# ScalarE makes the attention's edge one-hots and every second low one-hot of the permutation, by abs and relu

### Which function is being tuned?

```python
def mean_layer(xs, src, dst):                    # layer 1
    gathered = xs[src]
    sums = segment_sum(gathered, dst, N_NODES)
    counts = segment_sum(ones(E), dst, N_NODES)
    return sums / maximum(counts, 1.0)[:, None]

def attention_layer(x, edge_index, ...):         # layer 2: i = src, j = dst
    xh = (x @ lin_w.T).reshape(n, h, d)          # h = 4, d = 64
    alpha = a_dst[i] + a_src[j]
    alpha = where(alpha >= 0, alpha, 0.2 * alpha)
    ealpha = exp(alpha)
    denom = segment_sum(ealpha, i, n)
    attn = ealpha / (denom[i] + 1e-09)
    out = segment_sum(attn[:, :, None] * xh[j], i, n)
    ...
```

### What was edited?

In the attention, ScalarE makes the edge one-hots of batch b+1 after the exp of batch b: eight activations give AWAY = |key - iota| (one for each tile, with the key as the bias), and one gives relu(1 - AWAY). The two half one-hots of VectorE go, and its last two additions into the sums follow the weighing directly. In the mean layer, ScalarE makes the low one-hot of every permutation batch that uses buffer 1 in the same way, after its narrowing copy; VectorE keeps those of buffer 0. The keys `lo` are kept in float32 in place of float16.

```diff
-        lo16 = unit(0).bitcast(F16)[:, 0:KP]
+        lo32 = unit(0)
...
+                    def low_hot(k):
+                        b = k * 2 + 1
+                        if not (isinstance(k, int) and k == 0):
+                            act.wait_ge(low_act, k)
+                            act.wait_ge(placed, b - 1)
+                        for u in range(B):
+                            ins = nc.scalar.activation(AWAY[:, u, :], iotaF[:, :], ACT.Abs,
+                                                       bias=lo32[:, bass.ds(b * B + u, 1)], scale=-1.0)
+                        ins.then_inc(away, 1)
+                        act.wait_ge(away, k + 1)
+                        nc.scalar.activation(OHL[:, 1], AWAY[:, :, :], ACT.Relu, bias=1.0,
+                                             scale=-1.0).then_inc(low_act, 1)
+
                     def spreads(j):
                         for q in range(4):
                             for s in range(2):
                                 t = j * 4 + (FIRST + q)
                                 narrow(t * 2 + s, s, t)
+                                low_hot((j * 4 + q) * 2 + s)
...
                     def spread(b, s):
                         ring_free(dve, placed, b)
-                        hot(OHL, s, b, iotaF[:, :], lo16).then_inc(low, 1)
+                        if s == 0:
+                            hot(OHL, s, b, iotaF[:, :], lo32).then_inc(low, 1)
...
-                        hold(pe, "tensor", low, b + 1)
+                        if s == 0:
+                            hold(pe, "tensor", low, half + 1)
+                        else:
+                            hold(pe, "tensor", low_act, half + 1)
...
                 @block.scalar
                 def _(act):
+                    def one_hot(b, s):
+                        if not (isinstance(b, int) and b == 0):
+                            act.wait_ge(oh_ready, b)
+                        for u in range(B):
+                            ins = nc.scalar.activation(AWAY[:, u, :], iotaF[:, :], ACT.Abs,
+                                                       bias=by_src_key[:, bass.ds(b * B + u, 1)], scale=-1.0)
+                        ins.then_inc(away, 1)
+                        act.wait_ge(away, b + 1)
+                        if not (isinstance(b, int) and b < 2):
+                            act.wait_ge(agg_done, (b - 1) * B)
+                        nc.scalar.activation(OH[:, s], AWAY[:, :, :], ACT.Relu, bias=1.0, scale=-1.0).then_inc(oh_ready, 1)
+                    one_hot(0, 0)
+
                     def turn(t):
                         for s in range(2):
                             b = t * 2 + s
                             act.wait_ge(al_ready, b + 1)
                             nc.scalar.activation(MSG[:, s, :, H * D:HA], AL[:, s, :, :],
                                                  ACT.Exp).then_inc(exp_ready, 1)
+                            one_hot(b + 1, 1 - s)
...
                             if not first:
-                                dve.wait_ge(agg_done, b * B)
-                            one_hot_half(b + 1, 1 - s, 0)
-                            if not first:
-                                take_sums(b - 1, 6, places)
-                            one_hot_half(b + 1, 1 - s, 1).then_inc(oh_ready, 1)
-                            if not first:
-                                take_sums(b - 1, 7, places)
+                                for u in (6, 7):
+                                    take_sums(b - 1, u, places)
```

More of the change, by code:

```diff
@@ L703, in build @@
             OHH = ph.sb("OHH", [P, B, LB], F16)
+            AWAY = ph.sb("AWAY", [P, B, P], F16)
             MV = ph.sb("MV", [P, 2, B, 2, LB], F16)
@@ L719, in build @@
             low, high, moving = ph.sem("low"), ph.sem("high"), ph.sem("moving")
+            low_act, away = ph.sem("low_act"), ph.sem("away")
             placed, taken = ph.sem("placed"), ph.sem("taken")
@@ L773, in spreads @@
                                 narrow(t * 2 + s, s, t)
+                                low_hot((j * 4 + q) * 2 + s)
                             if q % 2 == 1:
                                 take_block(j * 2 + q // 2, q // 2)
+                    act.wait_ge(seq, 4)
                     spreads(0)
@@ L890, in _ @@
                     link(nc.vector.tensor_scalar(tmp, tmp, 127, None, ALU.bitwise_and))
-                    link(nc.vector.tensor_copy(lo16, tmp))
+                    link(nc.vector.tensor_copy(lo32, tmp))
                     def spreads(t):
@@ L925, in plain, with move @@
                             add(t * 2 + s, s, t)
-                    def move(b, s, k, first, last):
+                    def move(b, s, half, k, first, last):
                         if first and not (isinstance(k, int) and k == 0):
                             pe.wait_ge(rows_ready, k)
-                        hold(pe, "tensor", low, b + 1)
+                        if s == 0:
+                            hold(pe, "tensor", low, half + 1)
+                        else:
+                            hold(pe, "tensor", low_act, half + 1)
                         pe.wait_ge(moving, b + 1)
@@ L966, in spreads @@
                                     at = (q % 2) * 4 + 2 * s + i
-                                    move(k * 8 + at, i, k, at == 0, at == 7)
+                                    move(k * 8 + at, i, k * 4 + at // 2, k, at == 0, at == 7)
                             if q % 2 == 1:
@@ L1296, in build @@
             MSG = ph.sb("MSG", [P, 2, B, HA])
+            AWAY = ph.sb("AWAY", [P, B, P], BF16)
             keys_in = [ph.sem(f"keys_in{s}") for s in range(2)]
@@ L1301, in build @@
             msg_ready, agg_done, added, seq = ph.sem("msg_ready"), ph.sem("agg_done"), ph.sem("added"), ph.sem("seq")
-            part_ready = ph.sem("part_ready")
+            part_ready, away = ph.sem("part_ready"), ph.sem("away")
             sums_bank = [2 + u % 6 for u in range(B)]
@@ L1342, in take_sums @@
                         nc.vector.tensor_tensor(to, to, bank(sums_bank[u])[:, 0:HA], ALU.add).then_inc(added, 1)
[L1344 to L1349, removed]
                     def weigh(s, q):
@@ L1364, in _ @@
                     one_hot_nodes(0)
-                    one_hot_edges(OH, 0, 0, by_src_key).then_inc(oh_ready, 1)
                     def turn(t):
```

### What does the profiler show before the change?

One profiled execution on the slowest core, in us unless ns is written; L12 is line 12 of the kernel. 1 busy time (PEld: TensorE's weight loads), 2 busy tenths in 40 slices (PEclk: granted clock), 3 DMA queues, 4 the chain that ended last, 5 costly groups with the idle time before them and its releaser, 6 DMA issues. The chain is left out here.

```text
span 10706.2 us, 191175 instructions
## 1 busy us (share of the span) xinstructions
PE 6654.8 (62%) x56824; PEld 5643.4 (53%) x56825; DVE 6203.6 (58%) x9514; ACT 1286.0 (12%) x2098; POOL 6561.4 (61%) x6528
## 2 busy tenths in 40 slices
PE   4334444432588888888566666666647777777565
PEld 3334444432455555556455555555526666666465
DVE  4666666514566676665411111116858888888787
ACT  0221111110000000000100000005710000000053
POOL 1777777774477777775277777772007777777500
PEclk5555555555677777777555555555558888888755
DMA  1111111121122222221122333326723333333375
GB/s 30 46 47 46 46 44 46 48 52 30 47 50 49 50 50 49 50 50 34 34 77 77 79 78 77 78 77 181 239 68 105 104 103 104 104 104 103 95 244 154
DMA packets 567272, 842.81 MB, mean 79 GB/s; under 512 B 166266, under 2 KB 228764, under 8 KB 567224
## 3 DMA queue, kind: packets, MB, share of 16 engines
q1 hardware_dynamic: 332296, 514.90, 15.0%
q0 software_dynamic: 234928, 327.28, 14.2%
HBM read 652.22 MB, written 189.42 MB: 79 GB/s over the span
## 5 line engine op out<-in xcount | busy, mean ns | idle before, releaser
L291 POOL DMA_INDIRECT gate_a_G<-gate_table,idx_now x1616 | 1533.5, 949 | 1247.2 <-DVE idx_now L312 727.5
L291 POOL DMA_INDIRECT mean_G<-x_pad,idx_now x1616 | 1758.1, 1088 | 673.5 <-issue 510.3
L291 POOL DMA_INDIRECT attention_G<-att_table,idx_now x1616 | 1670.6, 1034 | 591.9 <-issue 503.4
L291 POOL DMA_INDIRECT edge_a_G<-edge_table,idx_now x1616 | 1535.3, 950 | 766.3 <-issue 471.6
L344 PE MATMUL PS<-mean_G,mean_OH 128*128 128x65 f32 x3232 | 741.6, 421 | 1126.7 <-DMA mean_G<-x_pad,idx_now 1125.0
L1431 PE MATMUL PS<-attention_MSG,attention_OH 128*128 128x260 f32 x3232 | 1213.3, 551 | 364.1 <-DVE parts L1342 363.4
L2050 PEld LDWEIGHTS PS<-parts,gate_a_OHT 128*128 128x128 bf16 x19392 | 1351.2, 112 | 109.8 <-issue 109.8
L312 DVE COPY idx_now<-src_idx 128x8 uint32 (+1 forms) x408 | 72.1, 177 | 2285.4 <-DMA edge_a_G<-edge_table,idx_now 1285.2
L2050 PE MATMUL PS<-parts,gate_a_OHT 128*128 x19392 | 1385.8, 244 | 0.0
L344 PEld LDWEIGHTS PS<-mean_G,mean_OH 128*128 128x128 f32 x3232 | 704.5, 330 | 1177.3 <-issue 1177.3
L1431 PEld LDWEIGHTS PS<-attention_MSG,attention_OH 128*128 128x128 f32 x3232 | 864.7, 282 | 647.4 <-DVE parts L1342 470.1
(11 more groups left out here) (442 smaller groups left out, 8327.3 us busy)
## 6 DMA issues: line engine op xcount, KB each, us to landing
held<-gate_a_HS SPq DMA_DIRECT2D x202, 260.0 KB, 2.4
gate_b_HS<-held SPq DMA_DIRECT2D x202, 260.0 KB, 3.2
attention_KEYS<-key_flat SPq DMA_DIRECT2D x203, 256.0 KB
one_hots<-mean_OHB SPq DMA_DIRECT2D x202, 256.0 KB, 2.1
edge_a_KEYS<-key_flat SPq DMA_DIRECT2D x202, 256.0 KB, 3.8
held<-edge_a_HS SPq DMA_DIRECT2D x202, 256.0 KB, 2.1
edge_b_HS<-held SPq DMA_DIRECT2D x202, 256.0 KB, 3.4
edge_b_OH<-one_hots SPq DMA_DIRECT2D x202, 256.0 KB, 3.3
```

Source lines behind the costliest of these rows:

```text
L291: pool.indirect_dma_start(out=ring(s, u), out_offset=None, in_=table, in_offset=bass.IndirectOffsetOnAxis(ap=idx_now[:, s, u:u + 1], axis= ...
```

### What were the times without the change?

| what | value |
|---|---|
| time, median of 3 | 10706.6 us (10698.0 to 10714.29) |
| profiled execution's own time | 10708.0 us |
| its span | 10706.2 us |
| PE busy | 6654.8 us (62%) |
| DVE busy | 6203.6 us (58%) |
| ACT busy | 1286.0 us (12%) |
| POOL busy | 6561.4 us (61%) |

### What was predicted before the run?

The prediction took GpSimd's gather issue to bound both changed stages. Less holding, 63 us in the attention and 30 us in the mean layer, gave 10707 - 93 = 10614 us, with 8 chances in 10 for 10540 to 10690 us.

### What happened to the run time?

The kernel needs nearly the same time, 0.2% less.

The kernel takes 10686.9 us (median; 10679.1 to 10696.7) against 10709.7 us before (10698.0 to 10716.3): ratio 0.998, 95% interval 0.9971 to 0.9988. That is 23 us less (0.2%), where 93 were forecast.

A forecast was written before the change was run, and what follows sets the result against it.

The forecast's parts named there:

- the holds: GpSimd gathers: an issue starting while VectorE runs a tensor_tensor from SBUF ends 0.82 us after it; undisturbed 0.93 us.
- The bound: Both changed stages: GpSimd's gather issue bounds them; one-hots leaving VectorE are not on the path as work.
- The attention, 0.31 us less holding: Attention: one issue per batch is held 0.31 us by the two removed operations; over 202 batches, 63 us gained.
- The mean layer, "0.3 us less holding": Mean layer: each of 104 batches loses one of seven long operations, estimated 0.3 us less holding, 30 us gained.
- The time: Whole kernel: 10614 us, with 8 chances in 10 of lying between 10540 and 10690 us.
- two terms of the sum: Savings in the whole kernel: 63 us from the attention and 30 us from the mean layer, together 93 us.
- The weaker way out: Both stages: saved holds only fall on remaining products, issues coming every 1.24 us; time unchanged; within 0.2%: 0.10.
- TensorE's slack: Attention: TensorE has slack, busy 409 of 500 us; its sums start 1.4 us earlier, which only adds slack.
- ScalarE's time: Attention: nine new operations, about 3.5 us a batch, fit in 10.8 us, a batch ahead and behind the exp.
- The slower way: ScalarE: table reloads or otherwise late exp, 0.6 us a batch, would give about 10770 us; slower: 0.06.

### Why was the prediction right about the holds and wrong in the mean layer?

**Main cause.** The change gained 23 us and not 93 because its two parts pull against each other. The attention's part gains (44 us when it is the only change), and the mean layer's part loses (35 us when it is the only change). The mean layer loses although the change takes work off VectorE. The issue of the gathers by GpSimd bounds the stage, and a gather takes longer than its 0.94 us (it is held) when, about 0.12 us after its start, VectorE is in an operation with both inputs in SBUF; it then ends 0.82 us after that operation. Without the low one-hot the gather right behind a held one starts just as a product of high one-hot and payload does, 1.23 us long. In the trace of the change 79 of 103 such gathers took 2.0 us, where all 104 took some 1.43 us before; 23 came first and took 0.94 us, and then the gather behind took 1.96 us. The mean's 1616 gathers took 1793.7 us in place of 1758.1.

**The bound: right.** The prediction took GpSimd's gather issue as the bound of both stages and the one-hots' work as off the path. In every trace the stretch followed the gathers' busy time: -54.5 us of it in the attention shortened that stage's stretch by 54.5 us, +35.6 us in the mean lengthened it by 34.7 us, while VectorE's 314 us less work counted for nothing by itself.

**The holds: right.** The prediction read that a gather ends 0.82 us after the VectorE operation that holds it. In the traces of the two kernels and of all five variants of them, gathers behind these operations end 0.81 to 0.83 us after them. The Trainium skill's page "SBUF — State Buffer", section "SBUF: two separate sides", says the same in general: a VectorE operation with two SBUF inputs and a GpSimd operation that reads SBUF (the gather reads its indices, `idx_now`, there) share a port pair under an exclusive lock, which the one that starts first keeps for its whole instruction, while the other waits. The trace agrees for a gather behind a VectorE operation (1.43 us beside a 0.68 us one, 2.00 us beside a 1.23 us one); the other way round it shows far less (last section).

**The attention, 0.31 us less holding in each of 202 batches = 63 us: right in sign, too high.** The gathers' time beyond 0.945 us each fell from 143 to 89 us in the whole change, 0.27 us a batch, and by 43 us when only this part was made. The rate of one hold a batch was read from three batches. In the whole trace of before, the half one-hots hold 154 gathers, for 48 us in all, and 70 of the 202 batches have no such hold.

**The mean layer, "0.3 us less holding" in each of 104 batches, 30 us gained: the step that failed, sign included.** It measured 0.35 us more in each of the 104 batches (752 gathers in the 1100 us between 900 and 2000 us before, 730 after: 11.70 and 12.05 us a batch). The estimate gave each of the seven long operations of a batch its share of the holding, so that one operation fewer meant fewer holds. But where an operation stands decides. The next gather can be held from 1.24 us after the end of the operation that held the last one (0.82 us to that gather's end, 0.30 us of gap, 0.12 us into the next), and VectorE's sequence decides what it meets there. Counted over the whole stage, by which operation ended 0.8 us before a held gather did: before, the products held 206 gathers for 82 us and the high one-hots 112 for 52 us; after, the products held 184 for 155 us, the high one-hots 9 for 2 us, and the mean layer's own one-hots, which had held none, 23 for 23 us. The removed one-hots' holds were few: all low one-hots together held 95 gathers for 31 us before and, with only half of them on VectorE, still 90 for 21 us after. This could have been looked for in the trace of before: 1.24 us after the first product comes the high one-hot, and with the low one-hot gone the sequence moves up until it is the second product. With a useless copy of the one-hot back on VectorE the mean's stretch went back from 2309.8 to 2275.1 us, with half of it to 2222.7 us, below both; with the product cut in two halves it fell to 2211.8 us.

**The time, within the stated 10540 to 10690 us: luck.** 10686.9 us lies 3 us below the upper end, with one of the two terms of the sum wrong in sign.

**The weaker way out, that "the saved holds only fall on the remaining products":** the prediction named it with no change as its outcome. It is what happened in the mean layer, and it went beyond no change, as a gather that had met the rest of a 0.68 us operation met a 1.23 us one almost whole.

**TensorE's slack: right, though its sums start only 0.3 us earlier and not 1.4.** From a batch's score addition to its first sum matmul the median is 6.11 us before and 5.81 us after; these matmuls still wait for VectorE's additions into the sums (282 us between 3000 and 5000 us in the kernel after). The stretch still followed the gathers, so this cost nothing.

**ScalarE's time: right.** Eight abs take 2.43 us and the relu 1.06 us, the 3.5 us a batch estimated. They stand behind the exp:

```profile
3808.72 0.23 ACT L1361 ACTIVATE attention_MSG<-attention_AL 128x32 f32<-128x32 f32 x1 [6.70 <-DVE attention_AL L1405]
3808.85 2.43 ACT L1348 ACTIVATE attention_AWAY<-iotaF,parts 128x128 bf16<-128x128 f32 x8
...
3811.32 1.06 ACT L1354 ACTIVATE attention_OH<-attention_AWAY 128x1024 f32<-128x1024 bf16 x1
```

**The slower way, a reload of ScalarE's function table between abs, relu and exp:** it did not come. The attention stage shows one load of 1.3 us in either kernel. The Trainium skill's page "ScalarE: Activation LUTs", section "Table sets: the hidden batching unit", says that cheap functions such as relu and abs are in every table set; the trace agrees, with one load for 1624 abs, 203 relu and 202 exp.

**What stays open.** The two parts alone add up to -9 us, and together they gave -23 us. By the intervals the parts are known to about 14 us each and the whole to 9 us, and they were compared with different executions of before, so this difference is not shown to be real. The attention's stretch differs by some 10 us among kernels whose attention is the same (2131.1 to 2142.3 us), again all in how long the issues take: in the trace of the change the weighing products hold 235 gathers for 85 us and the small copies of indices 50 for 5 us, and with the attention's part alone it is 251 for 94 us and 82 for 8 us. The three longer ones ran on one chip and one of the shorter on another; whether that is the cause was not tried.

### What carries over to other kernels?

Where gathers issued by GpSimd bound a stage, count not VectorE's work but what each gather meets: follow the chain from one hold to the next (in this kernel, end of the holding operation, plus 0.82 us for the rest of the gather, plus the gap of 0.30 us, plus 0.12 us into the next gather) through VectorE's sequence as it will be after the change. Cutting a long operation with two SBUF inputs in pieces can be worth more than taking one away: in this kernel the product made in two halves cut the mean's stretch from 2309.8 to 2211.8 us, at 0.06 us of extra VectorE time each (1.29 against 1.23 us). A stage that gets slower when work is taken away from it can be a sign of such a tie; adding half a microsecond of useless work tests it, as it did here (2222.7 us of stretch in place of 2309.8).

### What did the runs show of the hardware?

A gather that comes first costs the VectorE operation little. Here is the second product of another batch of the kernel after:

```profile
1706.77 1.30 DVE L883 TENSOR_TENSOR mean_MV<-mean_OHH,parts 128x1024 f16<-128x1024 f16 x1 [0.15 <-DVE mean_OHH L878]
1706.82 0.94 POOL L291 DMA_INDIRECT mean_G<-x_pad,idx_now  x1 [0.30 <-issue]
1708.00 1.21 DVE L843 TENSOR_TENSOR mean_OH<-iotaF,key 128x1024 f32<-128x1024 f32 x1
1708.07 1.96 POOL L291 DMA_INDIRECT mean_G<-x_pad,idx_now  x1 [0.30 <-issue]
```

The product took 1.30 us in place of 1.23, so this gather, 0.94 us long, kept it for 0.07 us at most, where a product that comes first costs the gather over 1 us; and the gather after it was held by the next operation instead. Which comes first is decided within hundredths of a microsecond: in this batch and in the one where the gather took 2.00 us (product at 1718.61, gather at 1718.65) the product starts some 0.04 to 0.05 us ahead of the gather. In the traces of both kernels and of the five variants, a gather that starts up to 0.03 us behind such an operation is let through, one that starts over 0.045 us behind it is held, and between the two either happens. The page "SBUF — State Buffer" of the Trainium skill, section "SBUF: two separate sides", has either side keep the pair for its whole instruction; for the gather's 0.94 us the trace doesn't bear that out.

An addition on VectorE with one input in PSUM held nothing. In the attention of the kernel before, this addition has been running for 0.11 us when the gather starts, and the gather still takes its 0.94 us, where 1.13 us would follow from a hold (3222.31 + 0.82 - 3222.00):

```profile
3221.89 0.42 DVE L1342 TENSOR_TENSOR parts<-parts,PS 128x260 f32 x1
3222.00 0.94 POOL L291 DMA_INDIRECT attention_G<-att_table,idx_now  x1 [0.31 <-issue]
```

Operations with both inputs in SBUF are not the only ones that hold. Early in the mean layer, in either kernel, 50 gathers are held for 61 us in all by a predicated copy of 2.00 us, and end 0.78 to 0.80 us after it. One of them, in the kernel before:

```profile
430.31 2.00 DVE L853 COPY_PREDICATED parts<-parts 128x1664 f32<-128x1664 uint16 x1 [0.15 <-DVE parts L850]
430.58 2.51 POOL L291 DMA_INDIRECT mean_G<-x_pad,idx_now  x1 [0.30 <-issue]
```
